# An AdaLN block with a decay scan and a spiking FFN: ScalarE's FFN chunk 5 ahead of x's modulation, VectorE's scaling of x ahead of y's statistics, and another order in slots 0, 1 and 13

**Profiler page.** How to read it: one execution, slowest core, us unless ns; L and a number is a source line. 1 busy time by engine, 2 the same in 40 slices (tenths; PEclk the granted TensorE clock), 3 DMA queues, 4 the chain that set the end, 5 groups by cost and what they waited for, 6 DMA issues and landing times.

```text
span 651.5 us, 7235 instructions
## 1 busy us (share of the span) xinstructions
PE 591.1 (91%) x2465; PEld 467.7 (72%) x2465; DVE 542.9 (83%) x858; ACT 421.7 (65%) x577; POOL 304.6 (47%) x259
## 2 busy tenths in 40 slices
PE   8998998769899898989989898998979899979995
PEld 7776886558678686867868686886858678757774
DVE  5598875988979889799988989899987887786566
ACT  4336753675766668577766857767774776685751
POOL 2663553453537346263734635463562627262540
PEclk8989999779989898999989999999979989999998
DMA  9402252665483646646454554835463452621200
GB/s 351 180 22 95 66 193 71 198 172 143 129 227 79 149 152 161 172 131 167 148 149 152 154 171 129 225 106 126 160 173 118 130 130 51 176 80 50 66 32 32
DMA packets 91764, 88.21 MB, mean 135 GB/s; under 512 B 70096, under 2 KB 70096, under 8 KB 91472
## 3 DMA queue, kind: packets, MB, share of 16 engines
q1 hardware_dynamic: 91440, 86.96, 46.6%
q10 hardware_dynamic: 288, 0.79, 0.3%
HBM read 50.87 MB, written 22.72 MB: 113 GB/s over the span
## 4 chain that ended last, share of the span: by engine, by line
PE 44%; DVE 27%; ACT 12%; DMA 8%; issue 7%; POOL 1%; SPq 1%; DVEq 0%; ACTq 0%
PE drive L1233 18%; PE fc_ps L1195 12%; PE pair L1195 12%; DVE h L880 4%; DMA by_token<-y_planes 3%; DVE stats_y L859 3%; ACT hidden_f L623 3%; ACT h L681 3%; DMA y_planes<-by_token 2%; DVE spikes L916 2%; ACT hidden_f L630 2%; DVE stats_m L859 2%; DVE x L944 2%; ACT by_token L697 2%; DVE drive L916 1%
## 5 line engine op out<-in xcount | busy, mean ns | idle before, releaser
L487 POOL TENSOR_TENSOR sq_lo<-hidden_f,sq_hi 128x512 fp32r<-128x512 f32 x111 | 163.5, 1477 | 191.4 <-ACT sq_hi L634 190.2
L1195 PE MATMUL fc_ps<-m_hi,fc_hi 128*128 128x512 f32 x256 | 108.2, 423 | 46.9 <-ACT hidden_f L623 46.2
L623 ACT ACTIVATE hidden_f<-fc_ps 128x512 f32<-128x512 f32 x128 | 75.0, 586 | 79.8 <-PE fc_ps L1195 79.8
L1195 PE MATMUL fc_ps<-m_hi,fc_lo 128*128 128x512 f32 x256 | 105.4, 412 | 0.0
L1233 PE MATMUL drive<-sq_hi,proj_hi 128*128 128x512 f32 x256 | 104.3, 408 | 0.8 <-DVE x L933 0.8
L1233 PE MATMUL drive<-sq_hi,proj_lo 128*128 128x512 f32 x256 | 103.3, 403 | 0.0
L1233 PE MATMUL drive<-sq_lo,proj_hi 128*128 128x512 f32 x256 | 102.8, 402 | 0.0
L1195 PEld LDWEIGHTS fc_ps<-m_hi,fc_hi 128*128 128x128 f32 x256 | 50.1, 196 | 67.8 <-ACT hidden_f L623 56.5
L1195 PE MATMUL fc_ps<-m_lo,fc_hi 128*128 128x512 f32 x256 | 84.6, 413 | 0.0
L634 ACT ACTIVATE sq_hi<-hidden_f 128x512 fp32r<-128x512 f32 x128 | 80.6, 630 | 3.7 <-DVE hidden_f L989 0.2
L630 ACT ACTIVATE hidden_f<-hidden_f 128x512 f32<-128x512 f32 x124 | 78.3, 633 | 3.8
(11 more groups left out here) (129 smaller groups left out, 1080.0 us busy)
## 6 DMA issues: line engine op xcount, KB each, us to landing
xt<-x_tok SPq DMA_DIRECT2D x16, 512.0 KB, 6.0
xc<-x_ch SPq DMA_DIRECT2D x16, 512.0 KB, 7.3
rows_m<-stat_rows_m SPq DMA_DIRECT2D x15, 512.0 KB, 4.6
out_ch<-x SPq DMA_DIRECT2D x15, 512.0 KB, 5.3
h<-x_ch SPq DMA_DIRECT2D x14, 512.0 KB, 6.7
rows_x<-stat_rows_x SPq DMA_DIRECT2D x14, 512.0 KB, 5.1
x_planes<-by_token SPq DMA_DIRECT2D x14, 512.0 KB, 3.7
y_planes<-by_token SPq DMA_DIRECT2D x13, 512.0 KB, 2.8
```

What stands on the lines that cost most here:

```text
L487: nc.gpsimd.tensor_tensor(sq_lo[:, k, :], sq[:, k % SQ, :], sq_hi[:, k, :].bitcast(F32), ALU.subtract).then_inc(sq_lo_ready, 1)
L623: nc.scalar.activation(relu[:, k % RELU, :], half(fc_ps, k % 2), ACT.Relu).then_inc(relu_ready, 1)
L1195: last = nc.tensor.matmul(out, w[:, columns:columns + P], x, start=i == 0, stop=i == n - 1)
```

**Old kernel.**

- median of three runs: 659.77 us
- profiled execution: 653.26 us, span 651.5 us
- TensorE matmul busy: 591.1 us (91%)
- VectorE busy: 542.9 us (83%)
- ScalarE busy: 421.7 us (65%)
- GpSimd busy: 304.6 us (47%)
- mean granted TensorE clock: 0.958
- chain that ended last: PE 44%, DVE 27%, ACT 12%, DMA 8%, issue 7%

**Task.**

```python
# x (8, 1024, 256) f32; ln: layer norm over the last axis
sa, ca, ga, sb, cb, gb = modulation(c)          # silu(c) @ wmod, one row per batch
ga, gb = (2 * (g >= 0) - 1) * maximum(abs(g), 0.25) for both gains

h = ln(x) * (1 + ca) + sa
q, v, g = h @ Wq.T, h @ Wv.T, h @ Wg.T
state = decay_scan(v, decay)                    # state[t] = decay * state[t-1] + v[t]
y = (ln(q * state) * ln_gamma + ln_beta) * silu(g)
x = x + ga * (y @ Wo.T)

h = ln(x) * (1 + cb) + sb
drive = square(relu(h @ W_fc.T)) @ W_proj.T     # 256 -> 1024 -> 256
spikes = 5 steps of mem = 0.9 * mem + drive - (mem > 1); count of (mem > 1)
x = x + gb * spikes / 5
```

**Patch.** On ScalarE, in slots 2 to 12, chunk 5 of the FFN stands ahead of x's modulation and chunks 6 and 7 behind it. On VectorE the two scalings of x stand ahead of y's statistics. On SyncE the read of m's rows is issued ahead of y's transposing read. Slots 0, 1 and 13 have further moves: in slot 0 y's statistics and inverse deviation ahead of x's part, in slot 1 both scans and a spike pass ahead of y's normalisation, with relu 3 ahead of z's high part, and in slot 13 z's high part and x1's planes later. No operation is added or removed.

```diff
@@ -439,10 +439,10 @@
                     planes_to_memory(s + A)
                 if live(s, B):
                     statistics_out("m", s + B)
+                if live(s, B):
+                    statistics_in("m", s + B)
                 if live(s, A):
                     planes_to_tokens(s + A)
-                if live(s, B):
-                    statistics_in("m", s + B)
                 if live(s, O):
                     x1_to_memory(s + O)
                 if live(s, A):
@@ -510,8 +510,8 @@
                 low(0, 6)
                 upper_plane(0)
                 x1_upper_plane(0)
+                inverse_std("y", 3)
                 inverse_std("x", 5)
-                inverse_std("y", 3)
 
             def slot(s, p):
                 if live(s, 0):
@@ -732,9 +732,11 @@
                         hidden(s, k)
                     affine_y(s - 1)
                     hidden_relu(s, 2)
-                    hidden_square(s, 2)
+                    hidden_relu(s, 3)
                     z_high(s)
-                    hidden_high(s, 2)
+                    for k in range(2, 4):
+                        hidden_square(s, k)
+                        hidden_high(s, k)
                 if ends(s):
                     hidden(s, 0)
                     hidden(s, 1, 2)
@@ -748,27 +750,34 @@
                 if live(s, 0) and s > 1:
                     hidden_relu(s, 0)
                     hidden_square(s, 0)
-                if live(s, O) and s > 1:
+                if live(s, A) and s > 1:
                     z_high(s)
                 if live(s, 0) and s > 1:
                     hidden_high(s, 0)
                     hidden(s, 1)
                     hidden(s, 2)
+                if live(s, O) and not live(s, A):
+                    z_high(s)
                 if live(s, A):
                     y_to_planes(s)
                 if live(s, 0):
-                    hidden(s, 3)
-                    hidden(s, 4)
+                    for k in range(4 if s == 1 else 3, 5):
+                        hidden(s, k)
                 if live(s, A):
                     gating(s)
-                if live(s, O):
+                if live(s, A):
                     x1_to_planes(s)
+                if live(s, 0):
+                    hidden(s, 5)
                 if live(s, X):
                     modulate_x(s, p)
                     h_high(s)
                 if live(s, 0):
-                    for k in range(5, F):
-                        hidden(s, k)
+                    hidden(s, 6)
+                if live(s, O) and not live(s, A):
+                    x1_to_planes(s)
+                if live(s, 0):
+                    hidden(s, 7)
                 if live(s, B):
                     modulate_m(s, p)
                     m_high(s, p)
@@ -1018,9 +1027,9 @@
                     spike_pass(s, 0)
                 if s == 1:
                     spike_pass(s, 1)
+                    scan(s, p)
                     spike_pass(s, 2)
                     normalise("y", s - 1, p)
-                    scan(s, p, [0])
                 if live(s, O):
                     gated(s)
                 if live(s, E) and s > 1:
@@ -1029,7 +1038,7 @@
                     scan(s, p, [0])
                 if live(s, O) and s > 1:
                     z_low(s)
-                if live(s, A):
+                if live(s, A) and s > 1:
                     scan(s, p, [1])
                 if s == 1:
                     z_low(s)
@@ -1054,12 +1063,11 @@
                 if live(s, X):
                     centre("x", s, p, 0)
                     centre("x", s, p, 1)
-                if live(s, A):
-                    stats_of("y", s)
                 if live(s, X):
                     scale("x", s, 0)
                     scale("x", s, 1)
                 if live(s, A):
+                    stats_of("y", s)
                     stats_settled("y", s)
                     moments_of("y")
                 if live(s, S):
@@ -1114,10 +1122,10 @@
                 scale("x", 0, 0)
                 scale("x", 0, 1)
                 m_low(0, 0)
-                h_low(0)
                 stats_of("y", 0)
                 stats_settled("y", 0)
                 moments_of("y")
+                h_low(0)
                 stats_of("x", 0)
                 stats_settled("x", 0)
                 moments_of("x")
```

**Forecast.** With TensorE's wait gone, VectorE was taken as the next limit: 0.8 us a slot, about 9 us over eleven slots, plus about 3 us in slot 1, together 12 us, giving 648 us, with a range of 639 to 657.

**Outcome.** Change in run time: -4.3%.

The changed kernel takes 632.68 us in the median of four runs (628.81 to 634.07). The kernel before takes 660.4 us beside it (658.85 to 661.23). The ratio is 0.9573, with a 95% interval of 0.9523 to 0.9624: 27.7 us faster, where 12 had been forecast. The profiled execution has a span of 632.2 us at a mean granted clock of 0.982, against 651.5 us at 0.958. The spans differ by less than the medians, 19.3 against 27.7 us, since the profiled execution of the kernel before (653.26 us) was 7.1 us faster than its median and that of the changed kernel (633.99 us) 1.3 us slower.

A forecast was written before the change was run, and what follows sets the result against it.

The forecast's parts named there:

- The wait of TensorE goes, and x's modulation is not later: Mid slot: with chunk 5 ahead of x's modulation, TensorE's 3.06 us wait (46.2 in all) goes; the modulation is not later.
- A slot takes 37 us, and only the wait in it is to be gained: Middle slots: a 37 us stretch, about one slot, has TensorE busy 34.01 us and idle 3 us, in one wait.
- VectorE sets the next limit: Middle slots: VectorE, busy 35.15 us of 37 and idle 1.85, keeps TensorE from gaining all 3 us.
- 0.8 us gained in a slot of 37: Middle slots: gain put at 0.8 us a slot, about 9 us over eleven slots.
- About 3 us from slot 1: Slot 1: the scans fill part of the 6.1 us in which VectorE waits for y's rows, gaining about 3 us.
- The way to the other side: GpSimd's subtractions of chunks 5 and 6 stretch VectorE operations by 1.5 us a slot, to about 666 us; chance of slower 0.07.

**Why the direction was right and the size was not.**

The main cause of the 27.7 us is that TensorE no longer stands still in mid slot for the relu of the FFN's chunk 5 (relu 5), and so no longer loses its clock behind that wait. With chunk 5's place on ScalarE changed alone, the kernel took 617.94 us where the kernel before took 657.2. The rest of the change took part of that gain back, mainly through the order of two issues on SyncE: with that order put back, the changed kernel took 611.19 instead of 632.68 us.

- **The wait of TensorE goes, and x's modulation is not later. Right.** All eleven waits for relu 5, 35.5 us together, are gone. (The prediction gave this wait 46.2 us in all; that sum holds other waits for a relu too.) The three operations of chunk 5 fit where ScalarE had been idle, and x's modulation now starts with no idle time ahead of it.

- **A slot takes 37 us, and only the wait in it is to be gained. This step failed: it had no term for the clock.** The stretch read for the sum was one of the better ones, at a granted clock of 1.00. The mean over ten slots was 38.3 us. Of the eleven waits for relu 5 before, seven are followed by a first matmul of 0.79 or 0.80 us, at half clock, and behind an eighth the clock falls to half within 2 us. The seven slots of the ten that follow such a fall take 38.2 to 39.7 us, the other three 36.8, 36.9 and 37.7. With eleven spare matmuls in each gap, and nothing else changed, a slot took 37.2 us and the kernel 645.56 instead of 657.2 us. So some 12 us (7 to 18 by the interval) is what the lost clock cost.

- **VectorE sets the next limit. Right, but its work was taken as fixed, at 35.15 us a slot.** That left 0.8 us a slot to be gained. With chunk 5's move alone a slot went to 35.0 us, of which VectorE is busy 33.10 and waits 1.48 for m_hi, the high part of m. Its operations had become shorter: x's centring fell from 4.01 to 2.39 us and m's scaling from 3.50 to 1.28, while m's centring rose from 1.29 to 2.39 and the low part of h from 1.23 to 1.92. The four together fell by 2.05 us. They are long where they lie beside GpSimd's work. In the eight traces of this case 731 of the 128x512 centring and scaling operations lie beside no GpSimd operation of over 0.5 us (by more than 0.1 us), and none of these took over 0.70 us; beside one they took up to 2.55. The Trainium skill, "GPSIMD Engine Reference", section 1, has GpSimd's memory interfaces shared with VectorE, in contention when a VectorE instruction has two inputs in SBUF. These operations have two, and the traces agree. No run changed GpSimd's work alone, so what the overlap costs is read from the timelines and not isolated.

- **The order of two issues on SyncE had no term either, and it cost the most.** The prediction passed over the read of m's rows going ahead of y's transposing read. On the kernel before, this swap alone gave 692.63 instead of 655.0 us: y's transposed data came 2.1 us later, x's scaling and modulation and relu 5 stood behind it, and TensorE's wait grew from 3.06 to 5.18 us. In the changed kernel x's scaling no longer stands behind y's statistics, so TensorE is spared that wait, but VectorE waits 22.1 us in all for the data. Undoing the swap there brings the wait to 2.5 us and gains 15 to 21 us.

- **0.8 us gained in a slot of 37 gives 36.2 us, and the changed kernel's slots take 36.55. That nearness is luck.** Two things the sum left out nearly cancel: VectorE's shorter work takes a slot to 35.0 us, and the order on SyncE brings it back to 36.55. What is left of the miss is mainly the start, 38.3 and not 37. The profiled execution of the kernel before also lies 7.1 us below its median, so even a sum over all its slots would have come out low.

- **About 3 us from slot 1. The size stays open.** In the changed kernel's trace the second slot starts 1.3 us earlier than before. No run had the moves in slots 0, 1 and 13 alone, but two pairs of kernels differ by them; the two of a pair ran on different chips. With SyncE's old order put back in the changed kernel the second slot's y starts on ScalarE at 145.17 us, with chunk 5's move alone at 150.45; the times differ by 2 us by the ratios and 7 by the medians, and x's scaling differs between the two as well. With chunk 5 and x's scaling both put back in the changed kernel it starts at 148.03 us, with SyncE's swap alone at 151.50; the times differ by 9 to 15 us.

- **x's scaling ahead of y's statistics is worth nothing beside chunk 5's move in the slots, but much alone.** Alone it gave 629.02 us instead of 657.2: it halved TensorE's wait to 1.5 us, behind which the clock stayed whole in the middle slots. With chunk 5 moved too, a slot is 35.0 us, as without it.

- **The way to the other side, GpSimd's subtractions of chunks 5 and 6 stretching other VectorE operations to some 666 us, did not come to pass.** With chunk 5 moved they did fall beside other operations and stretched them, by 1.1 and 0.7 us, but they left m's scaling, which had been stretched by 2.2. The price was also not added up: 1.5 us in eleven slots, less the 12 us of gain, comes to 664 us.

**What to carry to other kernels.**

When a busy engine waits once per stage, price the wait by the stage's mean length over the run and not by one stretch, and look at the granted clock behind the wait: here waits of 3 us cost another 1 us each in clock on the mean, and waits of half that cost none. In a list that has several moves, price each one, the order of DMA issues too: here one read put ahead of another, whose own issue takes 0.3 us, delayed what hung on the other by 2.1 us and cost 37.6 us in all. Durations of VectorE's two-input operations are no constants where GpSimd works beside them; a change of order moves the overlap, and busy time with it.

**What the runs showed of the hardware that was not expected.**

- **Waits of nearly the same length end at different clocks.** In the kernel before, waits of 2.84, 2.85 and 2.86 us were followed by a first matmul of 0.80, 0.79 and 0.80 us, and others of 2.84 and 2.85 by one of 0.51. Two of them:

```profile
330.71 0.80 PE L1195 MATMUL fc_ps<-m_hi,fc_hi 128*128 128x512 f32 x1 [2.84 <-ACT hidden_f L623]
...
368.87 0.51 PE L1195 MATMUL fc_ps<-m_hi,fc_hi 128*128 128x512 f32 x1 [2.84 <-ACT hidden_f L623]
```

  Of the ten waits of 1.5 to 2.0 us in the middle slots of the kernel with x's scaling moved alone, none was followed by a slow matmul. Of the eleven of 4.8 us or more in slots 1 to 11 of the kernel with SyncE's order changed alone, all were. The runs of the kernel before spread over 650.5 to 663.9 us, and on one chip the slower ones show the lower clock: 653.87 us at 0.958, 662.89 at 0.943. Those of the kernel with chunk 5 moved alone spread over 1.6 us, and those of the kernel with x's scaling moved alone over 4.5.

- **A transposing read slows down when another read is put ahead of it.** Its issue on SyncE took a median of 2.13 us before and 4.08 us with the read of m's rows ahead, and one such read landed after 6.37 instead of 5.05 us. First the kernel before, then the one with the swap alone (shortest, median and longest issue in ns, first and last start):

```profile
L340 SPq DMA_TRANSPOSE by_token<-y_planes x13: 1938/2133/3313, 94.1 to 549.7; - x13
```

```profile
L340 SPq DMA_TRANSPOSE by_token<-y_planes x13: 1977/4083/4540, 94.4 to 584.3; - x13
```

  Which part of the DMA path they share was not tried.

- **Spare work can make a kernel faster.** 132 matmuls whose results nobody reads took 11.6 us off, since they kept the clock at 1.00 in all of the ten middle slots.
